# Gathering every third and fourth sequence position into contiguous tiles ahead of an LSTM's input products

**Profiler page.** The page is one execution under the profiler, slowest core; times in us unless marked ns, Lnnn a source line. Parts: engine busy times, 40 slices in busy tenths (PEclk is TensorE's granted clock), DMA queues, the critical chain, the costliest instruction groups (busy, mean ns, idle before and its releaser), DMA issues.

```text
span 2111.5 us, 26747 instructions
## 1 busy us (share of the span) xinstructions
PE 1474.4 (70%) x5344; PEld 1086.6 (51%) x5344; DVE 1515.7 (72%) x9480; ACT 732.8 (35%) x2122; POOL 192.9 (9%) x855
## 2 busy tenths in 40 slices
PE   4777777777877777776722331157759999999994
PEld 4666666666666666666611320044554554645542
DVE  6887887887887888888889999996564353433435
ACT  2333333333333333333322332251125354354444
POOL 2111111111111111212120000000000000000000
PEclk7555555555555555555555555588879999999997
DMA  4000000000000000000000000000000000000002
GB/s 134 1 1 1 1 1 1 1 1 1 1 1 1 1 1 1 1 1 1 1 1 0 1 1 0 1 0 0 0 0 0 0 0 0 0 0 0 0 0 79
DMA packets 13209, 12.60 MB, mean 6 GB/s; under 512 B 624, under 2 KB 10000, under 8 KB 13072
## 3 DMA queue, kind: packets, MB, share of 16 engines
q1 hardware_dynamic: 13072, 11.23, 1.9%
HBM read 7.03 MB, written 4.19 MB: 5 GB/s over the span
## 4 chain that ended last, share of the span: by engine, by line
DVE 52%; PE 37%; issue 6%; ACT 3%; DVEq 1%; POOL 0%; ACTq 0%; POOLq 0%
PE bank L1042 17%; PE bank L836 8%; DVE rowD L1405 3%; DVE wk L1242 3%; PE bank L795 3%; PE bank L1051 3%; DVE AE L1271 2%; DVE sc L1261 2%; DVE q L1419 2%; DVE xst L1199 2%; DVE sc L1168 2%; DVE sc L1225 2%; PE bank L1025 2%; DVE sc L1288 2%; DVE sc L1256 2%
## 5 line engine op out<-in xcount | busy, mean ns | idle before, releaser
L1042 PE MATMUL bank<-G,WihT 128*128 128x256 f32 (+2 forms) x624 | 293.6, 626 | 16.2 <-DVE G L1829 16.2
L795 PE MATMUL bank<-ident,AE 128*128 128x128 f32 x383 | 148.4, 457 | 208.9 <-DVE AE L1271 200.0
L846 PE MATMUL bank<-AE,yc 128*128 128x2 f32 x764 | 203.7, 359 | 29.4 <-DVE yc L1199 13.3
L592 ACT ACTIVATE v_raw<-I_tile,AE,NB 128x1 f32<-128x1 f32 x382 | 133.7, 381 | 237.0 <-DVE NB L1175 237.0
L846 PEld LDWEIGHTS bank<-AE,yc 128*128 128x128 f32 x764 | 181.8, 318 | 64.0 <-DVE yc L1199 43.9
L836 PEld LDWEIGHTS bank<-AE 128*128 128x128 f32 x764 | 182.5, 319 | 58.9 <-DVE AE L1309 58.9
L1042 PEld LDWEIGHTS bank<-G,WihT 128*128 128x128 f32 x624 | 127.7, 207 | 159.2 <-issue 116.7
L836 PE MATMUL bank<-AE 128*128 128x2 f32 (+31 forms) x764 | 198.7, 382 | 8.6
L585 ACT ACTIVATE sc<-sc 128x1 f32<-128x1 f32 x254 | 51.5, 203 | 431.4 <-DVE sc L1225 431.4
L929 PE MATMUL bank<-dx,pair_bf 128*128 128x448 bf16 (+1 forms) x54 | 26.1, 484 | 219.8 <-DVE dx L1371 219.8
L795 PEld LDWEIGHTS bank<-ident,AE 128*128 128x128 f32 x383 | 60.2, 198 | 230.5 <-DVE AE L1271 221.5
(11 more groups left out here) (469 smaller groups left out, 3031.2 us busy)
## 6 DMA issues: line engine op xcount, KB each, us to landing
out_dram<-xs SPq DMA_DIRECT2D x16, 256.0 KB, 3.2
adj_sb<-in_adj_dram SPq DMA_DIRECT2D x1, 256.0 KB, 2.8
b_bc<-in_L_gnn_b_dram SPq DMA_DIRECT2D x2, 64.0 KB, 2.8
W1s<-in_L_gnn_W_dram SPq DMA_DIRECT2D x1, 64.0 KB, 2.5
W2s<-in_L_gnn_W_dram SPq DMA_DIRECT2D x1, 64.0 KB, 2.3
Wg0s<-in_L_gnn_Wg_dram SPq DMA_DIRECT2D x1, 64.0 KB, 2.2
Wg1s<-in_L_gnn_Wg_dram SPq DMA_DIRECT2D x1, 64.0 KB, 1.9
bg_bc<-in_L_gnn_bg_dram SPq DMA_DIRECT2D x1, 64.0 KB, 3.5
```

The source lines that it names most:

```text
L592: ins = nc.scalar.activation(v_raw[odd][:, t:t + 1], I_[:, t, lead:lead + 1], ACT.Identity, bias=AE[:, t, here_a(j):here_a(j) + 1], scale=nb)
L795: ins = nc.tensor.transpose(banks[j % 2][:, t * P:(t + 1) * P], AE[:, t, here_a(j):here_a(j) + 1].to_broadcast([P, P]), ident[:])
L846: ins = nc.tensor.matmul(banks[odd][:, N:N + 2], yc[odd][:, 0, t:t + 1].to_broadcast([P, P]), AE[:, t, place:place + 2], start=(t == t0), ...
L1042: ins = nc.tensor.matmul(shaped(banks[4 * s + g_][:, :], shape), WT[which][:, 4 * (wd - 1) + g_, :], rhs, start=start, stop=stop)
```

**Starting point.**

- time, median of 3 runs: 2114.86 us (2114.61 to 2117.09)
- profiled execution: 2113.25 us, span 2111.5 us
- mean granted clock of TensorE: 0.658
- TensorE busy (PE): 1474.4 us, 70%
- VectorE busy (DVE): 1515.7 us, 72%
- ScalarE busy (ACT): 732.8 us, 35%

**Task.**

```python
def _lstm_last(Wih, Whh, bih, bhh, xs):      # xs [N, p, H], gates i, f, g, o
    def step(carry, x_t):
        h, c = carry
        g = x_t @ Wih.T + h @ Whh.T + bias
        i, f, gg, o = jnp.split(g, 4, axis=-1)
        c = jax.nn.sigmoid(f) * c + jax.nn.sigmoid(i) * jnp.tanh(gg)
        h = jax.nn.sigmoid(o) * jnp.tanh(c)
        return ((h, c), None)
...
h = jax.nn.relu(jnp.einsum('ts,bsh->bth', adj, x @ Wg0 + bg0))
h = jax.nn.relu(jnp.einsum('ts,bsh->bth', adj, h @ Wg1 + bg1))
for p in range(1, MAX_SKIP + 1):             # MAX_SKIP = 4, Tv = 256, Bv = 32, Hd = 128
    nw = Tv // p
    wins = h[:, :nw * p, :].reshape(Bv * nw, p, Hd)
    last = _lstm_last(Wih[p - 1], Whh[p - 1], bih[p - 1], bhh[p - 1], wins)
    idx = jnp.arange(nw) * p + (p - 1)
    h = h.at[:, idx, :].set(last.reshape(Bv, nw, Hd))
```

**Change tried.** After the last job of width 2 and of width 3, VectorE copies the positions of each step of the next width out of `hc[s]` into contiguous tiles (three of 4 x 85 columns, four of 4 x 64 columns), each with its own count on a semaphore. The input products of widths 3 and 4 wait for their copy and stream that tile. The tiles are ones that the earlier stages used and no longer need. Widths 1 and 2 are as before.

```diff
@@ -258,6 +258,8 @@
         T12 = UT[:, 1, 0:P]
         VT, Bn = Xp, rB
         hid = [m[:].rearrange("p t n -> p (t n)") for m in (junk, qtmp)]
+        taken = [[m[:].rearrange("p t n -> p (t n)") for m in four]
+                 for four in ((top, bottom, gam, msk), (wk, rF, rB, Z))]
 
 
         JOBS = []
@@ -273,6 +275,13 @@
         GATES = [3 if s_ == 0 else 4 for _, s_, _, _, _ in JOBS]
         NG = sum(GATES)
         PAIRS = CHUNKS // 2
+
+        FIRST_TAKEN = [k for k, job in enumerate(JOBS) if job[0] == 3][0]
+        TAKEN = NJ - FIRST_TAKEN
+
+        def taken_before(i, s, k):
+
+            return i * TAKEN + k - FIRST_TAKEN
 
         def jobs_before(i, k, s):
 
@@ -328,6 +337,7 @@
                              "Wn_ready, Wn_saved, X_ready, X_saved, VT_ready, VT_saved, B_ready, B_saved, QT_ready, "
                              "QT_saved").split(", ")]
         partner_ready = sem("partner_ready")
+        taken_ready = [sem(f"taken_ready{i}") for i in range(2)]
         sums_ready = sem("sums_ready")
         fix_ready = sem("fix_ready")
         fixed_ready = sem("fixed_ready")
@@ -1085,7 +1095,11 @@
 
                         if k >= 2 and step == 0:
                             pe.wait_ge(hid_ready, jobs_before(i, k - 1, s) + 1)
-                        ins = gate_products(k, s, 0, seq(hc[s]), True, step == 0)
+                        if k >= FIRST_TAKEN:
+                            pe.wait_ge(taken_ready[s], taken_before(i, s, k) + 1)
+                            ins = gate_products(k, s, 0, shaped(taken[s][step], shape), True, step == 0)
+                        else:
+                            ins = gate_products(k, s, 0, seq(hc[s]), True, step == 0)
                         if step > 0:
                             pe.wait_ge(hid_ready, jobs_before(i, k - 1, s) + 1)
                             ins = gate_products(k, s, 1, shaped(hid[s], shape), False, True)
@@ -1828,6 +1842,10 @@
                         dve.wait_ge(tanh_ready, jobs_before(i, k, s) + 1)
                         V.tensor_tensor(seq(hc[s]) if kept else shaped(hid[s], shape), g_[3],
                                         shaped(tcell[s], shape), ALU.mult).then_inc(hid_ready, 1)
+                        if kept and 2 <= wd < 4:
+                            dve.wait_ge(hid_ready, jobs_before(i, k, s) + 1)
+                            for nwd, nstep, nseq, _, nshape in JOBS[k + 1:k + 2 + wd]:
+                                V.tensor_copy(shaped(taken[s][nstep], nshape), nseq(hc[s])).then_inc(taken_ready[s], 1)
                 for s in range(2):
                     for t in range(T):
                         dve.wait_ge(hT_ready, (i * 2 + s) * T + t + 1)
```

**Effect.** Faster: a run takes 3.0% less time than it did.

| | before | after |
|---|---|---|
| time, median | 2114.86 us | 2051.51 us (2051.05 to 2051.54) |
| ratio to before | | 0.9698, 95% interval 0.9685 to 0.9711 |
| profiled execution, span | 2113.25 us, 2111.5 us | 2051.54 us, 2049.8 us |
| mean granted clock | 0.658 | 0.647 |
| TensorE busy | 1474.4 us | 1398.0 us |

The kernel is 63.4 us shorter, 3.0%. The forecast was 2054 us. In the page of after, TensorE lost 76 us of busy time and VectorE gained 19 us. The last line gives VectorE's busy tenths in 40 slices of the span: where the network runs, the last nine, it is busy about half of the time and still has room.

A forecast was written before the change was run, and what follows sets the result against it. The prediction took TensorE to bound the gate jobs. Contiguous products save 85 us, longer waits return 13 us and the lower clock 11 us: 61 us less, so 2054 us, between 2038 and 2074.

The forecast's parts named there:

- Contiguous input products take 85 us off TensorE, on the path.: Input products of widths 3 and 4, two sets, four passes: contiguous reads take 85 us less on TensorE, on the path.
- A shorter step 0 and the first copy lengthen the second set's wait, 13 us.: Second set's step 0 of widths 3 and 4: first set's shorter step 0 and 0.45 us copy take back 13 us.
- Stretches at the lower clock cost 11 us more.: Around the second set's waits, contiguous products lose half at the lower clock: 1.4 us more for each of eight, 11 us.
- The other copies fall into VectorE's idle time.: Copies on VectorE other than the first on each wait: they fall into its idle time.
- The rival, a clock that stays low through widths 3 and 4 (2220 us): Widths 3 and 4: longer waits keep the clock low, state products double, about 2220 us; chance of slower 0.03.

**Why the prediction was right.**

The main cause: TensorE was the bound of the gate jobs, and its input products were slow because the float32 columns that it read lay 12 and 16 bytes apart. (A product is one matmul record; the trace has two for each float32 matmul.) Made contiguous, eight products of 256 columns take 1.72 us and not 3.61 us, and eight of 340 columns 2.29 us and not 3.61 us. With the same copies laid at the old spacing in other tiles, the kernel took 2117.46 us, against 2114.86 us before and 2051.51 us with the change; in those same tiles at 8 bytes' spacing it took 2049.23 us.

- **Contiguous input products take 85 us off TensorE, on the path.** Right. 176 products are 0.165 us shorter and 240 are 0.235 us shorter, 85.4 us. Part of it, the first set's step 0, only lengthened waits (next point).
- **A shorter step 0 and the first copy lengthen the second set's wait, 13 us.** Right in mechanism, and nearly in size. The wait ahead of the second set's step 0 grew from 2.26 to 3.76 us at width 3 and from 1.22 to 3.15 us at width 4 (the time from the first set's start to the second's, less the six products' own), 3.4 us a pass, 13.7 us. Two runs bear it out. With only the first set's step 0 read in place, its products slow again, the second set started no later (5.38 us after the first, against 5.48), and the kernel was 7.0 us faster, 2044.49 us. With the old spacing in other tiles the step from first set to second set grew by 0.52 us at each width: that is the copy, 0.39 us of VectorE and the hand-over between the engines. The forecast took 0.45 us from a row that has no such time (its VectorE operation of 340 columns took 0.62 us); that the size came out nearly right is luck.
- **Stretches at the lower clock cost 11 us more.** The direction and the reason were right: the clock fell behind these waits before the change too, in all eight places (0.79 over 8 us each), and slow strided products lost little by it, contiguous ones lose more. The size was too large. Before, these stretches cost 0.78 us at width 3 and 0.11 us at width 4 of each pass, 3.5 us in all. After the change they cost 11.1 us (219.66 us in widths 3 and 4 against four times the 52.13 us of the passes' undisturbed widths), so 7.6 us more. The forecast had a loss in all eight places; six of eight had one, 1.7 us each save one of 2.7 us. With TensorE kept busy through the waits the granted clock was 1.00 in widths 3 and 4, all four passes took the same time, and the kernel took 2046.00 us even though the filling products held the real ones up by 5.5 us: so without idle time no such stretch came. The length of the wait alone does not decide: behind 1.2 us of waiting the clock fell in four of four places before the change, behind 1.7 us in none of four where the first set's step 0 alone was left reading in place, and behind 3.2 us in three of four after the change. Why two of eight places were spared is open.
- **The other copies fall into VectorE's idle time.** Right. The 56 copies add about 19 us to VectorE's busy time, and beyond the first of each width none delayed TensorE.
- **The rival, a clock that stays low through widths 3 and 4 (2220 us), did not come.** In the second pass after the change the clock was 0.52 in the 6 us after the wait at width 3, and then 1.00 for 17 us.

In sum 85.4 - 13.7 - 7.6 = 64.1 us, and widths 3 and 4 became 63.8 us shorter. The two spans differ by 61.7 us and the medians by 63.4 us, where 61 us were forecast. That the spans meet the forecast so closely is luck: the clock's term was 3 us too large, and stages that the change does not touch took 2.1 us more.

The Trainium skill says in "TensorE: Matmul & The Clock Gate", section "What's actually happening", that the array's clock is set to half or full rate by how busy TensorE has been recently. The trace agrees: the granted clock was 0.52 over the 6 us behind a wait of 3.76 us and stayed at 1.00 when that wait was filled. The skill's "SBUF — State Buffer", section "Door 1: The DMA port swizzle", has SBUF read in lines of 16 bytes, at full rate where two consecutive reads hit the same line. The runs come near that: at 8 bytes' spacing 256 columns take 0.226 us against 0.216 us contiguous. The same note holds that one may stride four float32 for free; here a spacing of four, 16 bytes, took 0.451 us, more than twice the contiguous time, and the measurement decides.

**What to carry to other kernels.**

Where TensorE is the bound and its moving operand is read with gaps, compare in the trace the time of a product on gapped columns with one on contiguous columns of the same width; if they differ by much (here 0.45 against 0.22 and 0.29 us), a copy on an idle engine that several products read can pay, here seven copies for 26 gate matmuls in each set and pass. Put the gathered operand only where TensorE is really the bound: products that merely fill a wait may stay slow, and here were better left slow: that kernel took 2044.49 us against 2051.51 us, and lost 5.1 us and not 11.1 us to the lower clock. When two variants differ by a few microseconds, look at the granted clock of each pass before giving the difference to the edit.

**What the runs showed of the hardware.**

- From 8 bytes' spacing on, a streamed float32 product's time went by the bytes that it spans: 512 columns at 8 bytes' spacing, 340 at 12 and 256 at 16 span about 4 KB each, and all took 0.45 us at 2.4 GHz (3.60 or 3.61 us for eight). Spacings over 16 bytes were not run.
- At 8 bytes' spacing the cost is 4 to 5% (0.30 against 0.286 us, 0.226 against 0.216 us), so a copy need not be fully dense.
- VectorE's copy took the same 0.38 to 0.40 us whether it copied 256 columns from 16 bytes' spacing or 340 from 12, and whether it wrote them contiguously or with gaps.
- With the change the lower clock came behind six of eight waits (3.2 us at width 4, 3.8 us at width 3) in one execution, and its cost (1.7 us, 2.7 us, or nothing) differed from pass to pass of the same loop. Before the change it came behind all eight, though they were only 1.2 and 2.3 us long.
- What a stretch at the lower clock costs depends on what is streamed in it: products of 256 columns at 16 bytes' spacing lost 0.11 us in all, contiguous ones 1.7 us.
